# Spherical conversion by half angles inside stage A's tail, and keys spread two tiles ahead

## The diff under test

The conversion moves out of stage B into the ends of stage A's programs, in eight pieces of 960 columns (four samples each), between the last gather groups. It uses phi = 2 atan(y / (|x| + sxy)), with quarter turns put back by sign, and theta = 2 atan(z / (sxy + rho)). Both quotients come from one reciprocal of the product of the denominators. `planes` keeps the half angles; the factor 2 goes into the first layer's matrix. The three sums are accumulated by the instructions that write the planes. The loads of the small weights move to the start of stage A. GpSimd spreads the keys of tile t + 2 in slot t, before it was t + 1, and the two mask matmuls of a tile's scores now stand ahead of the two key matmuls.

```diff
+        STRETCH_B = B // STRETCHES
+        SUMMED, DIVIDED, MASKED = 6, 7, 3
+        xy_rows = sq[:, 0:SW], x_s[:, 0:SW], pd_sb[:, 0, 0:SW]
+        root_rows = (kz[:].rearrange("p a e h k -> p (a e h k)").rearrange("p (r w) -> p r w", r=2)[:, :, 0:SW],
+                     ctx_s[:, :, 0:SW], pd_sb[:, 1:3, 0:SW])
+        phi_den = (vz[:].rearrange("p c o -> p (c o)")[:, 0:SW], maskb[:, 0, 0:SW])
+        theta_den = (sS[:].rearrange("p a h k -> p (a h k)")[:, 0:SW], maskb[:, 1, 0:SW])
...
@@ -407,12 +447,12 @@
                 if t == 0:
                     pe.wait_ge(minv_ready, b + 1)
                 for e in range(2):
-                    ch = 2 * (t % QT) + e
                     keys = minv[:, par, (2 * t + e) * CHUNK:(2 * t + e + 1) * CHUNK]
                     nc.tensor.matmul(s_ps[64 * e:64 * e + 64], negs[MASKS],
                                      keys.rearrange("p (o k) -> p o k", o=1).to_broadcast([32, HEADS, CHUNK]),
                                      start=True, stop=False)
-                    m = nc.tensor.matmul(s_ps[64 * e:64 * e + 64], qs[:, bass.ts(ch, CHUNK)], kz[:, t % 2, e],
+                for e in range(2):
+                    m = nc.tensor.matmul(s_ps[64 * e:64 * e + 64], qs[:, bass.ts(2 * (t % QT) + e, CHUNK)], kz[:, t % 2, e],
                                          start=False, stop=True)
                 m.then_inc(s_ready, 1)
@@ -727,9 +767,63 @@
             turned_probs(tail)
             values(tail, TILES - 1)
             rows(tail, B - 1, 1)
-            for q in range(QUADS):
-                bits(tail)
-                gather(B - 1, q, 0, K)
+
+            def piece(g):
+                q, k = divmod(g * GK, K)
+                if k == 0:
+                    bits(tail)
+                gather(B - 1, q, k, k + GK)
+
+            def squares_of(c):
+
+                act.wait_ge(g_done, (c + 1) * STRETCH_B * NG)
+                if c >= 3:
+                    act.wait_ge(sph_masked, (c - 2) * MASKED)
+                elif c == 2:
+                    act.wait_ge(topk_done, B * TILES)
+                elif c == 1:
+                    act.wait_ge(y_ready, B * 2)
+                nc.scalar.activation(root_rows[c % 3][:, 0, :], plane(c, 0), ACT.Square).then_inc(sph_squared, 1)
+                nc.scalar.activation(xy_rows[c % 3], plane(c, 1), ACT.Square).then_inc(sph_squared, 1)
+                nc.scalar.activation(root_rows[c % 3][:, 1, :], plane(c, 2), ACT.Square).then_inc(sph_squared, 1)
+                if c >= 2:
+                    act.wait_ge(sph_divided, (c - 2) * DIVIDED + 5)
+                nc.scalar.activation(phi_den[c % 2], plane(c, 0), ACT.Abs).then_inc(sph_squared, 1)
+
+            def roots(c):
+                act.wait_ge(sph_summed, c * SUMMED + 5)
+                if c >= 2:
+                    act.wait_ge(sph_divided, (c - 1) * DIVIDED)
+                elif c == 1:
+                    act.wait_ge(y_ready, B * 2)
+                act.wait_ge(sph_squared, c * 4 + 4)
+                nc.scalar.activation(theta_den[c % 2], root_rows[c % 3][:, 0, :], ACT.Sqrt).then_inc(sph_rooted, 1)
+                nc.scalar.activation(plane(c, 0), root_rows[c % 3][:, 1, :], ACT.Sqrt, accum_out=sums[:, 0, c:c + 1]).then_inc(sph_rooted, 1)
+
+            def angles(c):
+                act.wait_ge(sph_divided, (c + 1) * DIVIDED)
+                ratios = planes[:, 1:3, bass.ts(c, SW)]
+                nc.scalar.activation(ratios, ratios, ACT.Arctan).then_inc(sph_turned, 1)
+
+            piece(0)
+            piece(1)
+            squares_of(0)
+            piece(2)
+            piece(3)
+            squares_of(1)
+            roots(0)
+            pieces_in = ((4,), (5,), (6, 7), (8, 9), (10, 11))
+            for c in range(STRETCHES):
+                if c > 0:
+                    angles(c - 1)
+                if c + 1 < STRETCHES:
+                    roots(c + 1)
+                if c < len(pieces_in):
+                    for g in pieces_in[c]:
+                        piece(g)
+                if c + 2 < STRETCHES:
+                    squares_of(c + 2)
+            angles(STRETCHES - 1)
 
         STEPS = TILES * 7
 
@@ -834,6 +928,71 @@
             digits(B - 1, 1, 1)
             row_stats(B - 1, 1)
 
+            def sums_of(c):
+                x_, y_ = plane(c, 0).bitcast(I32), plane(c, 1).bitcast(I32)
+                yy, xx, zz = xy_rows[c % 3], root_rows[c % 3][:, 0, :], root_rows[c % 3][:, 1, :]
+                at = c * SUMMED
+                dve.wait_ge(sph_squared, c * 4 + 2)
+                nc.vector.tensor_tensor(xx, xx, yy, ALU.add).then_inc(sph_summed, 1)
+                dve.wait_ge(sph_squared, c * 4 + 3)
+                nc.vector.scalar_tensor_tensor(y_, x_, SIGN, y_, ALU.bitwise_and, ALU.bitwise_xor).then_inc(sph_summed, 1)
+                dve.wait_ge(sph_summed, at + 1)
+                nc.vector.tensor_tensor(zz, xx, zz, ALU.add).then_inc(sph_summed, 1)
+                nc.vector.tensor_scalar(yy, x_, 0, -PI / 2, ALU.is_lt, ALU.mult).then_inc(sph_summed, 1)
+                dve.wait_ge(sph_summed, at + 3)
+                nc.vector.tensor_scalar(root_rows[c % 3], root_rows[c % 3], BELOW_TINY, None, ALU.max).then_inc(sph_summed, 1)
+                dve.wait_ge(sph_summed, at + 4)
+                quarter = yy.bitcast(I32)
+                nc.vector.scalar_tensor_tensor(quarter, y_, SIGN, quarter, ALU.bitwise_and, ALU.bitwise_xor).then_inc(sph_summed, 1)
+
+            def turn_of(c):
+
+                dve.wait_ge(sph_turned, c + 1)
+                dve.wait_ge(sph_summed, (c + 1) * SUMMED)
+                nc.vector.tensor_tensor(plane(c, 1), plane(c, 1), xy_rows[c % 3], ALU.add).then_inc(sph_masked, 1)
+
+            def theta_of(c):
+                nc.vector.scalar_tensor_tensor(plane(c, 2), root_rows[c % 3][:, 1, :], TINY, plane(c, 2), ALU.is_ge, ALU.mult,
+                                               accum_out=sums[:, 2, c:c + 1]).then_inc(sph_masked, 1)
+
+            def phi_of(c):
+                dve.wait_ge(sph_masked, c * MASKED + 1)
+                nc.vector.scalar_tensor_tensor(plane(c, 1), root_rows[c % 3][:, 0, :], TINY, plane(c, 1), ALU.is_ge, ALU.mult,
+                                               accum_out=sums[:, 1, c:c + 1]).then_inc(sph_masked, 1)
+
+            def ratios_of(c):
+                den1, den2 = phi_den[c % 2], theta_den[c % 2]
+                at = c * DIVIDED
+                dve.wait_ge(sph_rooted, (c + 1) * 2)
+                nc.vector.tensor_tensor(den1, den1, den2, ALU.add).then_inc(sph_divided, 1)
+                if c > 0:
+                    turn_of(c - 1)
+                dve.wait_ge(sph_divided, at + 1)
+                nc.vector.tensor_tensor(den2, den2, plane(c, 0), ALU.add).then_inc(sph_divided, 1)
+                if c > 0:
+                    theta_of(c - 1)
+                nc.vector.tensor_tensor(plane(c, 2), plane(c, 2), den1, ALU.mult).then_inc(sph_divided, 1)
+                dve.wait_ge(sph_divided, at + 2)
+                nc.vector.tensor_tensor(plane(c, 1), plane(c, 1), den2, ALU.mult).then_inc(sph_divided, 1)
+                dve.wait_ge(sph_divided, at + 4)
+                nc.vector.tensor_tensor(den2, den1, den2, ALU.mult).then_inc(sph_divided, 1)
+                if c > 0:
+                    phi_of(c - 1)
+                dve.wait_ge(sph_divided, at + 5)
+                nc.vector.reciprocal(den2, den2).then_inc(sph_divided, 1)
+                dve.wait_ge(sph_divided, at + 6)
+                ratios, over = planes[:, 1:3, bass.ts(c, SW)], den2.rearrange("p (o n) -> p o n", o=1)
+                nc.vector.tensor_tensor(ratios, ratios, over.to_broadcast([P, 2, SW]), ALU.mult).then_inc(sph_divided, 1)
+
+            sums_of(0)
+            for c in range(STRETCHES):
+                if c + 1 < STRETCHES:
+                    sums_of(c + 1)
+                ratios_of(c)
+            turn_of(STRETCHES - 1)
+            theta_of(STRETCHES - 1)
+            phi_of(STRETCHES - 1)
+
         @block.gpsimd
         def _(pool):
             pool.wait_ge(w_in_landed, 96)
@@ -913,15 +1072,16 @@
                     h = t // QT
                     s = b * TILES + t
 
-                    if t % QT != QT - 1:
-                        spread_keys(b, t + 1)
-
-                    if t == QT - 1:
+                    if t % QT < 2:
+                        spread_keys(b, t + 2)
+                    elif t == QT - 1:
                         pool.wait_ge(misc_moved, misc_base(b) + (8 if first else 12))
                         spread_keys(b, t + 1)
+                        spread_keys(b, t + 2)
                     elif t == TILES - 1 and not last:
                         pool.wait_ge(misc_moved, misc_base(b) + (24 if first else 29))
                         spread_keys(b + 1, 0)
+                        spread_keys(b + 1, 1)
                     if t > 0 or not first:
                         normalise(s - 1, (t - 1) % TILES)
                     if t == QT + 1:
```

(113 more changed lines are left out.)

## The program it belongs to

```python
out = _chunk_attn(q, k, v, masks, W_in, b_in, W_out, b_out) + x      # then rows normalised
idx = top_k(2 * p.T @ p - xx[:, :, None] - xx[:, None, :], 30)
rel = pts[bidx, idx] - pts[:, :, None, :]
xr, yr, zr = (rel[..., 0], rel[..., 1], rel[..., 2])
sxy2 = xr * xr + yr * yr
r2 = sxy2 + zr * zr
rho = jnp.sqrt(jnp.maximum(r2, TINY))
sxy = jnp.sqrt(jnp.maximum(sxy2, TINY))
theta = jnp.arctan2(jnp.where(r2 < TINY, 0.0, zr), jnp.where(r2 < TINY, 1.0, sxy))
phi = jnp.arctan2(jnp.where(sxy2 < TINY, 0.0, yr), jnp.where(sxy2 < TINY, 1.0, xr))
sph = jnp.stack([rho, theta, phi], axis=-1)
feat = jnp.concatenate([sph, sph - jnp.mean(sph, axis=-1, keepdims=True)], axis=-1)
h = lrelu(bn(feat @ W1.T)); h = lrelu(bn(h @ W2.T)); h = lrelu(bn(h @ W3.T))
out = x + sum over neighbours of softmax(h) * x[neighbour]
```

## The kernel as it stood

| what | value |
| --- | --- |
| median of three runs | 5834.69 us (5831.51 to 5837.89) |
| the profiled execution's own time | 5827.65 us |
| its span in the trace | 5825.8 us |
| VectorE busy | 5315.0 us (91%) |
| TensorE busy | 4613.9 us (79%) |
| ScalarE busy | 3901.7 us (67%) |
| GpSimd busy | 2479.7 us (43%) |
| mean granted TensorE clock | 0.901 |

### One profiled run, no edit

How to read it: one execution, slowest core, us unless ns; L and a number is a source line. 1 busy time by engine, 2 the same in 40 slices (tenths; PEclk the granted TensorE clock), 3 DMA queues, 4 the chain that set the end, 5 groups by cost and what they waited for, 6 DMA issues and landing times. The chain is left out here.

```text
span 5825.8 us, 167066 instructions
## 1 busy us (share of the span) xinstructions
PE 4613.9 (79%) x62610; PEld 2686.8 (46%) x63182; DVE 5315.0 (91%) x7589; ACT 3901.7 (67%) x9258; POOL 2479.7 (43%) x3044
## 2 busy tenths in 40 slices
PE   6888888888888888888888888830185799999999
PEld 2444444444444444444444444420032666666666
DVE  7999999999999999999999999947898988888887
ACT  3777777777777777777777777753434666766766
POOL 3566666666667666666666666630000000000000
PEclk7999999999999999999999999965598899999999
DMA  0010001000100001000100010000000000000000
GB/s 30 16 31 17 16 17 31 16 17 17 31 17 16 17 20 27 17 16 17 31 16 17 17 31 16 9 5 0 0 0 0 30 26 30 26 32 30 26 30 26
DMA packets 135652, 114.61 MB, mean 20 GB/s; under 512 B 105328, under 2 KB 105840, under 8 KB 134640
## 3 DMA queue, kind: packets, MB, share of 16 engines
q1 hardware_dynamic: 134768, 102.73, 6.0%
HBM read 69.16 MB, written 33.55 MB: 18 GB/s over the span
## 5 line engine op out<-in xcount | busy, mean ns | idle before, releaser
L559 ACT ACTIVATE ohT<-oh_ps 128x512 bf16<-128x512 f32 x1920 | 1149.4, 614 | 439.9 <-PE oh_ps L453 314.2
L802 DVE MAX8 vals<-pd_sb 128x8 f32<-128x1024 f32 x1024 | 1203.7, 1214 | 138.5 <-ACT pd_sb L559 121.5
L807 DVE FIND_INDEX8 idx<-vals,pd_sb 128x8 uint16<-128x1024 f32 x1024 | 1245.1, 1219 | 0.0
L474 PEld LDWEIGHTS g_ps<-tparts,ohT 128*128 128x128 bf16 x23040 | 847.5, 97 | 343.8 <-issue 81.3
L809 DVE MATCH_REPLACE8 pd_sb<-vals,pd_sb 128x1024 f32<-128x1024 f32 x768 | 928.7, 1209 | 0.0
L474 PE MATMUL g_ps<-tparts,ohT 128*128 128x24 bf16 x23040 | 866.8, 174 | 68.3 <-issue 31.2
L1881 PEld LDWEIGHTS e_a_ps<-planes,e_oh 120*128 120x128 bf16 x24576 | 687.9, 97 | 292.8 <-issue 212.2
L1652 ACT COPY e_at<-e_a_ps 128x512 f32<-128x512 f32 x512 | 542.5, 1059 | 350.5 <-PE e_a_ps L1881 344.6
L1881 PE MATMUL e_a_ps<-planes,e_oh 120*128 120x32 bf16 x24576 | 702.5, 178 | 75.9 <-DVE e_oh L1809 46.8
L378 PE MATMUL pd_ps<-ctx_s 128*128 128x512 f32 x1024 | 639.2, 709 | 68.3 <-ACT pd_sb L559 65.8
L453 PE MATMUL oh_ps<-bitsT,code 128*128 128x512 bf16 x1348 | 549.8, 412 | 162.8 <-ACT bitsT L716 120.8
(11 more groups left out here) (234 smaller groups left out, 6654.0 us busy)
## 6 DMA issues: line engine op xcount, KB each, us to landing
ctx_s<-in_ctx SPq DMA_DIRECT2D x32, 512.0 KB, 4.6
maskb<-in_mask_Bx1x_ff SPq DMA_DIRECT2D x32, 512.0 KB, 6.3
x_s<-in_x SPq DMA_DIRECT2D x32, 512.0 KB, 5.5
y_spill<-y_s SPq DMA_DIRECT2D x32, 512.0 KB, 3.0
e_y<-y_spill SPq DMA_DIRECT2D x32, 512.0 KB, 3.9
out<-e_o SPq DMA_DIRECT2D x64, 256.0 KB, 2.0
table<-in_ctx SPq DMA_DIRECT2D x96, 4.0 KB, 5.9
pd_sb<-in_shape_constants SPq DMA_DIRECT2D x1, 1024.0 KB, 5.2
```

The source lines that it names most:

```text
L474: m = nc.tensor.matmul(found_ps[gi % 2][:, k % GK, t, :], ohT[:, k % OHR, bass.ts(t, P)], tparts[:, par, part, :], start=(part == 0), stop ...
L559: return nc.scalar.activation(dst, src, func, scale=scale, bias=bias)
L802: nc.vector.max(vals[:, i, :], pd_sb[:, (t + i) % RING, :]).then_inc(topk_step, 1)
L807: found = nc.vector.max_index(idx16[:, par, t + i, 8 * r:8 * r + 8], vals[:, i, :], work)
```

## Expected

VectorE was taken to set the loop's pace, and the conversion alone to hold the chip for 341 us. Conversion 181 us, with the keys' 5 us 186 us saved: 5649 us, range 5612 to 5688.

## On the chip

Faster: a run takes 4.5% less time than it did.

The changed kernel takes 5568.75 us (median of 4 runs, 5566.84 to 5576.42), where the kernel before, timed beside it, takes 5834.48 us. The ratio is 0.9547, 95% interval 0.953 to 0.9563. The profiled execution of after has a span of 5565.0 us, 260.8 us less than the 5825.8 us of before.

What follows compares the result with a forecast made beforehand.

Steps and rivals of the forecast that it cites:

- the failed step: Stage A's loop: spreading keys earlier removes no wait that ends last; 5 us gained, mostly from regrouped score matmuls.
- its worst case: Loop and conversion: pieces wait out both engines' chain, later key normalising costs the loop; near 5850 us, slower 0.02.
- The sum from the rows: Conversion on VectorE: reciprocal 6.0 us plus other passes, near 24 us a piece, 190 us for eight.
- The first root: Conversion's start: first roots come after four gather pieces, near 3831 us.
- The stalls: Conversion: 10 us of stalls, since ScalarE also has about 20 us of work per piece.
- The other side: Loop and conversion: delayed ScalarE and GpSimd stall every piece, keys cost the loop; near 5850 us, slower 0.02.
- The chain: Conversion: every piece waits out a full chain of both engines, some 45 us each.

## Review

### Why the prediction was wrong

The forecast was 5649 us, from 5612 to 5688; measured were 5568.75. The direction and the larger part, the conversion, were right, and one term failed: what the change in stage A's loop is worth.

**The loop: the failed step.** The prediction said that spreading the keys earlier "removes no wait that ends last" and gave the whole change in the loop 5 us, mostly for the regrouped score matmuls. The loop became 82.0 us shorter, and the regrouping is the cause: with it alone the kernel takes 5740.73 us instead of 5825.39, 84.7 us less. The two halves of a tile's scores go to different halves of the output's partitions. Once matmuls of one kind stand next to each other they run at the same time, and the scores take 1.41 us a tile instead of 2.73. The error was to take a loop whose VectorE is 96% busy as one in which TensorE's time is nearly free. The row that was read and undervalued is the wait of VectorE, before it takes the eight largest (MAX8), for the distances that ScalarE moves: 34.5 us in 1000, 138.4 us over the first 3700. These are moments at which the in-order chain TensorE, ScalarE, VectorE had fallen behind. With the regrouping alone this idle time falls to 62.3 us, and VectorE is 98.8% busy from 1000 to 2000 us.

That it is for the greater part TensorE's time that counts, and not the grouping as such, was shown by putting the time back. With six extra mask matmuls ahead of each tile's regrouped scores, which then take 2.70 us, the idle time rises again from 62.3 to 121.9 us, and the first sum behind the conversion, a mark for the length of the loop, comes at 4229.98 us instead of 4123.44, 4204.24 being that of the kernel before. Some 40 us of this step are a side effect: three short passes of VectorE over 16-bit data became longer. The rest, 66 us, is four fifths of the gain.

Much of what the score block saves does not come through. At 1.3 us in each of 256 tiles it would be 338 us. TensorE's busy time, though, fell only from 3073.85 us for 249 tiles to 2961.02 us for 255 within the first 3700 us, which is 0.7 us a tile. The mean granted clock there fell from 0.93 to 0.89 at the same time; what that took back was not measured apart. And of the 138.4 us that VectorE waited, 62.3 remain.

The Trainium skill says in "TensorE: Matmul & The Clock Gate", in Part 3 on packing small matmuls and in the table of "Why this matters for your kernels", that small matmuls whose outputs lie in distinct column groups run concurrently. This trace agrees for neighbours of one kind, 0.40 us for two; a key matmul and the mask matmul of the other half behind it ran one after the other, 1.07 and 0.40 us.

**The keys.** The prediction gave the keys of a tile, spread by GpSimd two tiles ahead instead of one, no cost outside its worst case. That the scores wait for no keys was right for the kernel before. That earlier keys cost nothing was not: with them alone the kernel took 5870.24 us, 44.9 us more, because GpSimd's later work then fell on VectorE's three 16-bit passes and made them 80 us longer in 3700. In the changed kernel this does not happen, and why not is open: the shortest of the three passes, 290 ns in the kernel before and 881 ns with the earlier keys alone, has a mean of 289 ns there. The loop ends at 3716.08 us, against 3717.91 with the regrouping alone. So beside the regrouping the keys are worth 2 us in single traces, not told from zero. The Trainium skill describes in "SBUF — State Buffer", under "SBUF: two separate sides", one port pair shared by VectorE and GpSimd, held for a whole instruction. One such pass of 0.29 us stood for 1.13 us, until 0.15 us after GpSimd's instruction was over, and agrees with it.

**The conversion.** For moving it into the end of stage A, in eight pieces with half the columns of reciprocals, 181 us were predicted; measured were 188.0 between the loop's end and the first sum, and 187.4 for the whole kernel with the conversion alone. The sum from the rows held: the reciprocal took 6.15 us against 6.0, a pass of 960 columns 1.15 us (1.07 from start to start) against 1.12, and VectorE 197 us from its first pass to its last, where 13 and 177 us of work and 10 of stalls had been forecast. The first root was put 33 us behind the loop's end and came after 32.8 us (3716.08 to 3748.86). The stalls were put at 10 us and were 3.7: ScalarE's turns, with two table loads and up to two gather pieces, stayed within VectorE's. That term is most of the 7 us between 181 and 188.

**The other side.** The prediction named a way to 5850 us: every piece of the conversion waits out a full chain of both engines, some 45 us, and the keys cost the loop time. The chain did not come about: VectorE nearly always had the next piece's additions to do while ScalarE loaded its table. The cost of the keys is real alone, as shown above, and does not appear in the changed kernel.

**What is open.** Behind the first sum the changed kernel needs 9.2 us more than the kernel before, which the change does not explain. Its four runs lie 9.6 us apart, so this may be scatter. It is not scatter everywhere: with the mask term left out this stretch took 1643.5 us and with six extra matmuls 1644.5, against 1621.6 in the kernel before, and the four runs without the mask term lie only 3.4 us apart. The code of that stretch is the same; TensorE's idle time grew in it, and why was not settled. Why three extra matmuls a tile cost three quarters of the gain and not half is open too. The granted clock from 1000 to 2000 us was 0.93 before, 0.90 with the regrouping and 0.91 with either number of extra matmuls, so the time per tile is not all that differs. The changed kernel without the earlier keys was not tried.

### What to carry to other kernels

Small matmuls whose outputs lie in different halves of the partitions should stand next to each other by kind: here that took a block from 2.73 to 1.41 us without any other change. The count and length in TensorE's timeline tell whether they overlap. An engine that is 96% busy still has idle time, and if that idle time is spent waiting for a chain that runs through a second engine, time saved on that engine can count up to the size of the idle time. Read the total of that wait over the whole loop as the upper bound (here 138.4 us, of which 76 came back), instead of taking the chain for covered. Moving GpSimd's work in time can slow VectorE's passes without any semaphore between them, so compare the mean length of each of VectorE's groups. And a forecast that comes true for the whole kernel can be wrong in its parts: without the mask term the kernel took the time expected because two misses, 75 us won in the loop and 22 lost behind it, met in the sum.

### What the runs showed of the hardware

- In the old order the first half's key matmul stands next to the second half's mask matmul, and these too write to different halves; yet they did not overlap (1524.73 with 1.07 us, then 1525.73). Mask beside mask (32 rows, bf16) and key beside key (128 rows, f32) did: 0.40 us for two, 1.08 us for four passes. Whether rows or type decide was not tried.
- A 16-bit pass of VectorE over 120 elements takes 290 ns on the average in the kernel before and 881 ns where GpSimd's double spread shifts its work onto it; MAX8 over 1024 f32 stayed at 1211 to 1213 ns in both.
- At the end of the loop, with GpSimd gathering beside the conversion, its step over 240 elements took 1071 ns on the average instead of 691, and single passes of VectorE over 960 columns up to 2.1 us instead of 1.15: the overlap of the two is not free.
- The loop ran faster at a lower granted clock, 0.90 against 0.93 of the full 2.4 GHz from 1000 to 2000 us. After TensorE had idled 3.86 us, the granted clock was 0.50 (1.2 GHz) from 1009.8 to 1012.5 us of the changed kernel, and a tile's scores took 2.54 us; at 1.00 they took 1.41.
